# A fused transformer block: steps of the first attention, and of the start of the second, in another order

### Which function is being tuned?

```python
x = x + tanh(g_xattn[0]) * L0_xattn(layernorm(x), ctx)   # stablemax attention, with projections Wq, Wk, Wv, Wo
x = x + tanh(g_ffn[0])   * L0_ffn(layernorm(x))          # 64 experts, top 8, capacity 128, and one shared expert
x = x + tanh(g_xattn[1]) * L1_xattn(layernorm(x), ctx)   # softmax attention, no projections
x = x + tanh(g_ffn[1])   * L1_ffn(layernorm(x))          # up, butterfly, gelu, butterfly, down
# stablemax: s = where(q.k >= 0, q.k + 1, 1 / (1 - q.k)); s / sum(s)
# the shared expert: (silu(x Wg) * (x Wu)) Wd * sigmoid(x wgate)
```

### What was edited?

In the first attention, the steps of the next half's queries are asked for two sets of chunks earlier, and the keys get a stream of their own, which starts with 14 empty steps and has two more inside. At the start of the second attention: GpSimd's addition for half 1 waits until half 0 is normalized; the queries of half 0 are sent half by SyncE and half by ScalarE, with the load of the values between; the first two parts of half 1's queries are sent as soon as they are turned, one by SyncE and one by ScalarE; `LATE_AT` leaves only one step of the shared expert (`sh_inner`) between the peaks of half 0, so that the two `sh_down` come behind them; the first four peaks of half 1 stand ahead of the first scores, and its others earlier.

```diff
--- before.py
+++ after.py
@@ -74,6 +74,9 @@
 CHUNKS = [(h, g, j) for h in range(HALVES) for g in range(GROUPS) for j in range(5)]
 
 SIDE_BY_SIDE = ((0, 1), (2, 3), (4,))
+
+
+QUERY_SETS, KEYS_BEHIND = 4, 14
 PRODUCTS = ((0, 0), (1, 0), (0, 1))
 
 
@@ -155,8 +158,9 @@
 
 
 def keys_steps(b):
-    return [[("keys", b)], [("key_mask", b)], [("key_round", b)], [("key_rest", b)], [("send_keys", b), ("values", b)],
-            [("set_values", b)]]
+    wait = [[], []] if b else []
+    return [[("keys", b)], [("key_mask", b)], *wait, [("key_round", b)], [("key_rest", b)],
+            [("send_keys", b), ("values", b)], [("set_values", b)]]
 
 
 def query_steps(h):
@@ -186,24 +190,32 @@
         keys.step()
     plan.append(("bias_parts",))
 
-    early, late = Stream(plan), Stream(plan)
+    early, keyed, late = Stream(plan), Stream(plan), Stream(plan)
     needed = {}
 
+    def step():
+        for stream in (early, keyed, late):
+            stream.step()
+
     def turn_to(h):
-        for name in needed.pop(h, []):
-            early.finish(name)
+        for stream, name in needed.pop(h, []):
+            stream.finish(name)
         if h + 2 < HALVES:
             plan.append(("load_x", h + 2))
         if h % 2 == 0 and h + 2 < HALVES:
             plan.append(("load_keys", h // 2 + 1))
         if 1 <= h <= 3 * SUMS:
             plan.append(("clear_sums", h - 1))
-        if h + 1 < HALVES:
-            needed.setdefault(h + 1, []).append(early.add(("queries", h + 1), query_steps(h + 1)))
         if h % 2 == 0 and h + 2 < HALVES:
-            needed[h + 2] = [early.add(("keys", h), keys_steps(h // 2 + 1))]
+            steps = [[]] * KEYS_BEHIND + keys_steps(h // 2 + 1)
+            needed.setdefault(h + 2, []).append((keyed, keyed.add(("keys", h), steps)))
+
+    def ask(h):
+        if h < HALVES:
+            needed.setdefault(h, []).append((early, early.add(("queries", h), query_steps(h))))
 
     turn_to(0)
+    ask(1)
     sets = [[5 * q + j for j in js] for q in range(HALVES * GROUPS) for js in SIDE_BY_SIDE]
     plan += [("scores", n) for n in sets[0] + sets[1]]
     for i in range(len(sets) + 3):
@@ -217,13 +229,13 @@
         after = sets[i + 2] if i + 2 < len(sets) else []
         if after and after[0] % PER_HALF == 0:
             turn_to(after[0] // PER_HALF)
+        if i + QUERY_SETS < len(sets) and sets[i + QUERY_SETS][0] % PER_HALF == 0:
+            ask(sets[i + QUERY_SETS][0] // PER_HALF + 1)
         plan += [("clip", n) for n in now]
-        early.step()
-        late.step()
+        step()
         plan += [("scores", n) for n in after[:1]] + [("log", n) for n in now] + [("exp", n) for n in now]
         if len(now) != 1:
-            early.step()
-            late.step()
+            step()
         plan += [("scores", n) for n in after[1:]]
         if i == len(sets) - 6:
             plan.append(("load_hots",))
@@ -313,13 +325,13 @@
 
 PEAKS_AT = (-2, -1, 0, 1, 3, 4, 5, 6, 9, 9, 9, 9, 13, 13, 13, 13)
 
-PEAKS_SECOND = (0, 1, 2, 3, 4, 5, 6, 7, 8, 8, 9, 9, 10, 10, 11, 11)
+PEAKS_SECOND = (-1, -1, -1, -1, 1, 2, 3, 4, 5, 6, 7, 7, 8, 8, 9, 9)
 
 
 SPLITS = (("split_up", 0), ("split_up", 2), ("split_con", 0), ("split_up", 4), ("split_up", 6), ("split_con", 4))
 SPLIT_AT, VALUES_AT = (13, 15, 17, 30, 31, 32), 8
 
-LATE_AT = (1, 3, 5, 7, 9, 11, 13)
+LATE_AT = (1,)
 
 KEYS_AT = (10, 11, 13, 15)
 
@@ -402,20 +414,22 @@
     plan += [("key_split1", 0, 0), ("load_k1", 0, 2)] + norm_units("q1", 0)[2:]
     plan += [("key_split1", 0, 1), ("load_k1", 0, 3)]
     late.step()
-    plan += [("turn_q1", 0)] + [("send_q1", 0, two) for two in range(PAIRS // 2)]
+    plan += [("turn_q1", 0)] + [("send_q1", 0, two) for two in range(2)] + [("load_v1", 0)]
     late.step()
-    plan += [("load_v1", 0), ("key_split1", 0, 2), ("key_split1", 0, 3)]
+    plan += [("key_split1", 0, 2), ("key_split1", 0, 3)]
+    plan += [("send_q1_a", 0, two) for two in range(2, 4)]
     plan += [("add_experts", 1, i) for i in range(SUMS)]
     beside_peaks = {4: norm_units("q1", 1)[:2], 7: norm_units("q1", 1)[2:],
-                    9: [("turn_q1", 1)]}
+                    9: [("turn_q1", 1), ("send_q1", 1, 0), ("send_q1_a", 1, 1)]}
     for n in range(HT * PAIRS // 2):
         plan.append(("peak", 0, n % HT, n // HT))
         plan += beside_peaks.pop(n, [])
         if n in LATE_AT:
             late.step()
     plan.append(("peaks", 0))
-    plan += [("send_q1", 1, two) for two in range(PAIRS // 2)]
+    plan += [("send_q1", 1, two) for two in range(2, PAIRS // 2)]
     late.step()
+    plan += peak_units(1, -1)
     plan.append(("scores1", 0))
     for n in range(20 * (HALVES + 1)):
         h, c = divmod(n, 20)
@@ -1312,6 +1326,9 @@
                 A.activation(whole[n % 2][:, :], wide.ap(key), ACT.Gelu,
                              bias=hid_bias[:, k:k + 1]).then_inc(wide.frees(key), 1)
 
+            def send_q1(h, two):
+                send_pairs(A, h, two)
+
             A.dma_start(ident[:, :], D["ident"]).then_inc(ident_in, 16)
             by_pair = D["bk"].rearrange("d (c r a) -> d c r a", c=CD, a=2)
             for r in range(4):
@@ -1326,7 +1343,7 @@
                      "sh_weights": sh_weights, "sh_split": sh_split_, "sh_up": sh_up, "sh_inner": sh_inner_,
                      "matrix": stage_matrix, "inside": inside, "across": across, "turn_up": turn_up,
                      "hots": hots, "turn": turn_got, "gate_up": gate_up, "key_split1": key_split1,
-                     "turn_q1": turn_q1, "peaks": turn_peaks, "exp1": exp1, "keep1": keep1,
+                     "turn_q1": turn_q1, "send_q1_a": send_q1, "peaks": turn_peaks, "exp1": exp1, "keep1": keep1,
                      "split_up": split_up, "split_con": split_con, "turn_f": turn_f, "up": up}
             for n, plan in enumerate((first, experts, last)):
                 if n:
@@ -1878,6 +1895,8 @@
                         G.wait_ge(*late.freed(("sh_down", h, 1)))
                     if i:
                         G.wait_ge(x_added, SUMS * (h - 1) + i)
+                    elif h == 1:
+                        G.wait_ge(ln_normed, HT * (norm_no["q1", 0] + 1))
                     G.tensor_tensor(half_of(h), half_of(h), fetched[i][:, :, :], ALU.add).then_inc(x_added, 1)
 
             def bias_out(h):
```

### Where does the old version spend its time?

The page is one execution under the profiler, slowest core; times in us unless marked ns, Lnnn a source line. Parts: engine busy times, 40 slices in busy tenths (PEclk is TensorE's granted clock), DMA queues, the critical chain, the costliest instruction groups (busy, mean ns, idle before and its releaser), DMA issues.

```text
span 1258.3 us, 17472 instructions
## 1 busy us (share of the span) xinstructions
PE 1052.7 (84%) x5635; PEld 764.0 (61%) x5635; DVE 821.2 (65%) x2051; ACT 702.6 (56%) x1351; POOL 358.4 (28%) x313
## 2 busy tenths in 40 slices
PE   4788887888876788989899866888898989899988
PEld 2344444444444677877687755656676767667567
DVE  4568688777777757665666475666666676765443
ACT  1899798888965425565554321244555455444542
POOL 2000000000000013777776520213253342423223
PEclk9798898998878889999999976568999999999998
DMA  6554525433120433888787441330322132120000
GB/s 147 119 145 133 147 72 164 138 105 81 52 104 34 142 102 91 186 221 231 183 210 181 85 138 39 106 96 3 109 62 78 26 102 68 57 68 1 20 18 17
DMA packets 97402, 128.42 MB, mean 102 GB/s; under 512 B 26976, under 2 KB 69344, under 8 KB 97056
## 3 DMA queue, kind: packets, MB, share of 16 engines
q1 hardware_dynamic: 83312, 106.91, 29.5%
q0 software_dynamic: 12288, 18.88, 8.2%
q10 hardware_dynamic: 1712, 1.51, 0.6%
HBM read 66.15 MB, written 30.70 MB: 77 GB/s over the span
## 4 chain that ended last, share of the span: by engine, by line
PE 48%; DVE 24%; ACT 12%; issue 7%; DMA 4%; POOL 1%; SPq 1%; ACTq 1%; POOLq 0%; DVEq 0%
PE psum L1084 5%; PE psum L1069 5%; PE psum L898 5%; PE psum L805 4%; PE psum L987 3%; PE psum L914 3%; PE psum L781 3%; PE psum L1016 3%; DVE peaks L1747 2%; ACT weights L1144 2%; DVE stats L1346 2%; DMA expert_sums<-made,sum_rows 2%; DVE normed L1387 2%; DVE weights L1467 2%; ACT weights L1140 2%
## 5 line engine op out<-in xcount | busy, mean ns | idle before, releaser
L1846 POOL TENSOR_SCALAR vareps<-moments 128x4 f32<-128x4 f32 x32 | 10.4, 324 | 547.9 <-DVE moments L1349 547.9
L781 PE MATMUL psum<-q_stack,k_stack 96*128 96x512 f32 (+1 forms) x256 | 131.2, 538 | 41.3 <-DVE weights L1467 22.8
L1283 ACT ACTIVATE weights<-psum 128x512 f32<-128x512 f32 x160 | 93.8, 594 | 91.0 <-PE psum L781 80.9
L1467 DVE SCALAR_TENSOR_TENSOR weights<-psum,weights 128x512 f32<-128x512 f32 x160 | 102.8, 681 | 48.8 <-ACT weights L1148 48.6
L1747 DVE TENSOR_REDUCE peaks<-psum 128x2 f32<-128x308 f32 x256 | 108.1, 469 | 30.4 <-PE psum L1018 29.9
L1016 PE MATMUL psum<-k_stack,q_stack 96*128 96x256 f32 x256 | 94.7, 421 | 35.0 <-DVE peaks L1747 19.8
L1866 POOL DMA_INDIRECT expert_sums<-made,sum_rows x64 | 103.9, 1624 | 60.0 <-DVE made L1717 35.7
L1891 POOL TENSOR_TENSOR hidden<-hidden_whole,hidden 128x512 fp32r<-128x512 f32 x64 | 82.2, 1284 | 121.2 <-DVE hidden L1795 121.2
L898 PE MATMUL psum<-feat_parts,w_shared_up 128*128 128x512 f32 x384 | 100.5, 413 | 8.7 <-DVE shared_silu L1591 4.0
L1084 PE MATMUL psum<-w_con_high,hidden 128*128 128x256 f32 x512 | 101.8, 297 | 0.0
L1140 ACT ACTIVATE weights<-psum 128x512 f32<-128x512 f32 x160 | 88.9, 597 | 23.1 <-issue 13.7
(11 more groups left out here) (211 smaller groups left out, 2403.9 us busy)
## 6 DMA issues: line engine op xcount, KB each, us to landing
expert_w<-in_expert_w SPq DMA_DIRECT2D x64, 384.0 KB
q_stack<-q_stage SPq DMA_DIRECT2D x96, 128.0 KB, 2.4
q_stack<-q_stage SPq DMA_DIRECT2D x192, 64.0 KB, 2.0
expert_sums<-zeros SPq DMA_DIRECT2D x6, 1408.0 KB, 7.9
fetched<-expert_sums SPq DMA_DIRECT2D x16, 512.0 KB, 4.9
rows_scratch<-rows SPq DMA_DIRECT2D x8, 640.0 KB, 3.2
k_raw<-in_k SPq DMA_DIRECT2D x16, 300.0 KB
x<-in_x SPq DMA_DIRECT2D x8, 512.0 KB, 4.6
```

Source lines behind the costliest of these rows:

```text
L781: T.matmul(to, k[0:row, head_at(head), :], q[0:row, head // 2, :], start=True, stop=True).then_inc(scored, 1)
L1467: V.scalar_tensor_tensor(weights[n % 9][:, :], score_bank[n % 5], 1.0, weights[n % 9][:, :], ALU.add, ALU.max).then_inc(weighted, 1)
```

### How long did it take before?

| | |
|---|---|
| time, median of 3 runs | 1251.69 us (1249.78 to 1254.32) |
| the profiled execution | 1260.09 us, span 1258.3 us, mean granted TensorE clock 0.906 |
| first attention and routing | about 0 to 400 us of the span |
| experts | about 400 to 720 us |
| second attention and last feed-forward part | about 720 us to the end |

### What was expected?

The bound was the second attention's start, where half 0's queries pass through every engine in turn. Terms -4.3 - 5 + 2 + 3 - 1.5 gave about -6 us, plus 1.5 us gain for the clock: 1244 us, range 1231 to 1256.

### Did it help?

The kernel now needs 1.6% less time.

The changed kernel takes 1233.65 us in the median (1229.21 to 1237.71), the kernel before 1252.29 us beside it (1249.78 to 1254.32): a ratio of 0.984, 95% interval 0.9805 to 0.9874. The forecast was 1244 us, 1231 to 1256; the direction and the range held, the size was put at less than half.

What follows compares the result with a forecast made beforehand.

Steps and rivals of the forecast that it cites:

- the path to the first scores of half 0: Start of the second attention: one half's queries pass through every engine in turn, and nothing else can fill the time.
- GpSimd's addition moved behind the normalization: Before half 0's peaks: GpSimd's waiting takes 4.3 us off the path; its addition then runs beside VectorE's splits.
- a little lost: Small unsized loss expected when GpSimd's addition runs beside VectorE's splits, set against the 4.3 us.
- The last product in the wait for the maxima: Before half 0's first scores: first product and most of four half 1 peaks fit TensorE's hole, some 5 us gained.
- The half clock that was feared for the second product: In half 0: the second last product only moves there, where at the half clock it may cost 2 us more.
- The four early peaks: Ahead of half 0's first scores: most of four half 1 peaks fit TensorE's hole, within the 5 us gained.
- ScalarE's issues: Amid half 0's peaks: twelve DMA issues ahead of the rounding VectorE waits on, estimated to lose 3 us.
- The way in which the time was to end slower: ScalarE's twelve issues hold VectorE 9 us, and keys and next queries collide in the first attention: about 1257 us; slower 0.16.
- The first attention: Work there only changes places; 0 to 3 us gained from fewer steps sharing two spare banks, entered as 1.5 us.
- The clock: A clock rising earlier because TensorE's hole is filled could add several us of gain, counted as 1.5 us.

### Why the direction was right and the size too small

The measured outcome is 1233.65 against 1252.29 us, ratio 0.984. The main cause is the start of the second attention: with that part of the change alone the kernel ran at a ratio of 0.9874 (0.9828 to 0.9921). Within it, three things act together: a shorter way to half 0's first scores, by GpSimd's wait and by the later last products (together 0.9954), and the fetch of half 2's expert sums leaving SyncE sooner, without which VectorE stands about 6 us in a new wait. With those two and only the fetch put ahead of the sends, the ratio fell to 0.9888 (0.9854 to 0.9923), about 8 us more (an estimate of 2 to 14 us from the two intervals).

Point by point, against the forecast of about 6 us from the terms and 1.5 us for the clock:

- **The term that was missing: SyncE's order.** The forecast looked at the path to the first scores of half 0 and ended there. It took the earlier sends only as what lets four peaks of half 1 run early. But SyncE issued 24 sends in 15.37 us (0.64 us each), and the fetch of half 2 stood behind them. With the wait and the later products but the sends in their old place, VectorE waited 5.76 us for GpSimd's addition of half 2, and TensorE 6.09 us behind it; with the later products alone VectorE waited 6.49 us. This could not be read as a wait in the kernel before: in its trace the same addition began at 801.2 us and the statistics of half 2 at 810.5 us, with no wait between, since the rest of half 0 was slower. With the second attention as before and a higher clock, the wait was 0.37 us in another trace. It was to be read from SyncE's timeline.
- **GpSimd's addition moved behind the normalization, forecast 4.3 us.** The way was right, the size too large in the trace. Alone it measured 4.6 us by the ratio (0.9963; 0.3 to 9.0 us), which cannot tell 4.3 us from 2.2. In the trace, where the way from half 0's statistics to its first maxima fell from 18.4 to 16.2 us, half of it comes back at once: the normalization fell from 5.68 to 1.38 us, but the split of `shared_inner`, which took 0.66 us before, now took 2.77 us beside the addition; "a little lost" was 2.1 us. The Trainium skill, "SBUF — State Buffer", section "Who interferes with whom", says that a VectorE instruction with two SBUF inputs contends with a GpSimd instruction that reads SBUF, as one in a two-port mode does, and that the later one is blocked until the first is done. By that rule the split had to wait; the trace agrees, also the other way round: the addition that began beside a split of the keys took 5.90 us for its two parts, and 4.84 us before.
- **The last product in the wait for the maxima, forecast 5 us gained and 2 us given back.** The mechanism held: in the changed kernel the first product ran while the maxima were sent. Alone the move gave 6.9 us (0.9945; 2.8 to 11.0), with the phase of half 0's peaks 27.6 us long before and 21.2 us with it, and this although it met the new wait of 6.49 us. The half clock that was feared for the second product did not come: it took 2.87 us in half 0, at a granted clock of 0.94 in the ten us around it. The four early peaks, counted in the same term, are worth nothing that the times could tell: in the second attention's part alone the ratio was 0.9892 without them and 0.9874 with them, intervals overlapping, and the traces differ by 3.5 us.
- **ScalarE's issues, forecast 3 us lost.** They cost about 1.2 us: the eleven issues after the first took 7.06 us, 0.64 us each and not 1.15, and VectorE waited 1.22 us for the rounding behind them. The phase of half 0's peaks took 22.3 us in the changed kernel, and 21.2 us with the later products alone, where ScalarE issues none; the half of half 0's sends that went to ScalarE was never tried by itself. The way in which the time was to end slower, 9 us of such a wait, did not come.
- **The first attention, forecast 1.5 us.** Alone 4.4 us by its ratio, 0.9965, with an interval of 0.9927 to 1.0004; in the trace of the changed kernel the attention began its last addition to x at 380.1 us, 2.7 us sooner than before, and at 374.8 us with this part alone. But eight traces with the first attention as before spread from 379.3 to 387.2 us, so the 2.7 us by themselves show nothing. Its size stays open between nothing and 9 us, and which of its moves does it was not tried. That the whole change has 0.984 and the second attention's part alone 0.9874 agrees with some 4 us.
- **The clock, forecast 1.5 us.** In 780 to 860 us the granted clock was 0.57 (mostly 1.2 GHz) in the profiled execution of before and 0.89 (mostly 2.4 GHz) in that of the changed kernel, and the traces differ by 28.7 us where the medians differ by 18.6. Most of the gap between the clocks is that one execution of before: with only the first attention changed the trace had 0.83 there. 14 unused matmuls in TensorE's idle stretch ahead of the first scores left the time at a ratio of 0.9991 (0.9961 to 1.0021), with 0.85 in the trace. An idle stretch filled is not by itself a gain. But time and clock do go together: the 31 runs of the kernel before have mean granted clocks from 0.904 (1262.8 us) to 0.923 (1246.1 us), and a straight line through them falls by 7.7 us for 0.01 of clock. The four runs of the changed kernel have 0.924 to 0.930, all above these. By that line the step from the one median clock (0.917) to the other (0.9255) goes with 6.5 us of the 18.6; this is an estimate. Whether the clock gives these, or follows from the waits that are gone, no run separates, so the forecast's 1.5 us is neither confirmed nor refuted.

### What carries over to other kernels?

When a path is shortened, look at every queue that feeds what comes after it, the DMA-issuing engine first: count its issues times their length (24 of 0.64 us here) and see what stands behind them, even if nothing waits for it yet. When a part of a reorder is tried alone, read its trace for a wait that the kernel before did not have: 6.49 us on VectorE, new with the later products alone, named the limit right behind the first. The times could not do it; 0.9963 and 0.9945 alone and 0.9954 together have intervals too wide to say whether the parts add up. An addition moved off one instruction lands on another: read what runs in its new place before the whole saving is counted.

### What did the runs show of the hardware that was not expected?

- One SBUF-to-SBUF send of 64 KB kept SyncE's queue for 0.59 us and ScalarE's for 0.61 us in the median, and in a row they started 0.64 us apart; twelve to twenty-four in a row are 7.5 to 15.4 us in which that engine issues nothing else. The Trainium skill, "DMA: Bandwidth & Descriptors", section "Issuing engines are not separate DMA queues", says that issuing from several engines only saves the sequencer's time, usually small beside the transfer. Here one send landed 2.0 us after its issue, and in a row of 24 the issue time was what counted.
- VectorE's subtraction with both inputs in SBUF is held up by GpSimd as the normalization is: 0.66 us alone, 2.76 and 2.77 us beside the addition.
- The same kernel's time moved by more than a per cent between executions (before: 1245.3 to 1262.8 us in 31 runs, at mean granted clocks of 0.920 and 0.904), and one trace of each kernel would have put the gain at 28.7 us.
